# Six edge steps a batch instead of seven, with late neighbours in three chunks of four

## The edit

A batch has six steps instead of seven. Five plain steps hold two places each of all four graphs (ten places a node); the sixth holds four values for each of 64 virtual rows a graph. A node may own up to three virtual rows (chunks of four values), so 24 values are listed for each node by three searches, and the second ranking of packed virtual rows is gone. The map that spreads virtual results is the sum of three one-hot maps for the layer 1 sum; layer 3 takes a maximum over three separate maps.

```diff
-NS = 12
-NS3 = 20
-NL = NS3 - NS
-KEEP = 16
-VG = N // GB
-STEPS = 7
+NS = 10
+CHUNKS = 3
+NL = 4
+NS3 = NS + CHUNKS * NL
+KEEP = 24
+VG = 64
+VR = GB * VG
+LATE = CHUNKS * GB
+MAPS = 6 * VR
+STEPS = 6
# lists, VectorE: 4 max, 4 match_replace, 4 max a group before, and 3 max, 2 match_replace on packed rows
+                    for r in range(3):
+                        for q in range(GB):
+                            left = REST[r - 1][q] if r else g4(adj, q)
+                            nc.vector.max(top[:, q, r * 8:(r + 1) * 8], left).then_inc(s_ls["max"], 1)
+                        if r < 2:
...
+                                nc.vector.match_replace(REST[r][q], top[:, q, r * 8:(r + 1) * 8], left, 0.0)\
...
-                    nc.vector.tensor_tensor(VT[c % 4][:, 2 * N:3 * N].rearrange("p (b r) -> p b r", b=GB),
+                    nc.vector.tensor_tensor(PC[u].rearrange("p (b r) -> p b r", b=LATE),
...
# lists, GpSimd: the sum of the three maps
+                    nc.gpsimd.tensor_tensor(total, chunk[0], chunk[1], ALU.add).then_inc(s_ls["psum"], 1)
...
+                    nc.gpsimd.tensor_tensor(total, total, chunk[2], ALU.add).then_inc(s_ls["psum"], 1)
# lists, ScalarE
-                    nc.scalar.copy(VT[e % 4][:, 0:2 * N], bank(7)[:, 0:2 * N])
+                    nc.scalar.copy(VT[d % 3][:, 0:VR], bank(4)[:, 0:VR])
...
+                    nc.scalar.copy(VT[d % 3][:, 2 * VR:MAPS], bank(6, 2)).then_inc(s_ls["trc"], 1)
# layer 1, TensorE: the gather, for all steps
-                            for g in range(2):
-                                last = mm(bank(5 + g), g4(RPARTS[v][:, w3], (q // 3) * 2 + g), OHB[w][:, g * GC:(g + 1) * GC],
+                        for b in range(GB):
+                            last = mm(bank(5 + b // 2)[:, (b % 2) * 256:(b % 2 + 1) * 256], g4(RPARTS[v][:, w3], b),
+                                      OHB[w][:, b * 256:(b + 1) * 256], start=(b % 2 == 0 and w3 == 0), stop=True,
# layer 1, GpSimd: the sum over places
+                    if q == 0:
...
+                        nc.gpsimd.tensor_tensor(total, first, second, ALU.add).then_inc(s_l1["fold"], 1)
+                    elif q < STEPS - 1:
+                        nc.gpsimd.tensor_tensor(first, first, second, ALU.add).then_inc(s_l1["half"], 1)
...
+                        nc.gpsimd.tensor_tensor(out, total, first, ALU.add).then_inc(s_l1["fold"], 1)
# layer 3, TensorE and VectorE: the spread by three maps
-                        mm(bank(6), VSN, BD[1 - v], start=True, stop=True).then_inc(s_l3["un"], 1)
+                    if q >= 3 and active(T - 1, G):
...
+                        for h in range(2):
+                            at = (q - 3) * GC + h * 256
+                            last = mm(bank(6)[:, h * 256:(h + 1) * 256], VSN[:, h * N:(h + 1) * N], BDC[1 - v][:, at:at + 256],
...
-                        nc.vector.tensor_tensor(FM[1 - v], YT[1 - v], bank(6), ALU.max).then_inc(s_l3["max"], 1)
+                        nc.vector.tensor_tensor(FM[1 - v], YT[1 - v] if q == 3 else FM[1 - v], bank(6), ALU.max)\
```

More of the change, by code:

```diff
@@ L55 @@
 NW = 13
[L56 removed]
+WORK_SIZE = 18000
 LOADS = 26
@@ L245, in build @@
         s_ls = {n: sem(f"lists_{n}") for n in (
-            "max", "rep", "late", "kept", "rows", "rowsc", "rank", "rl", "ptl", "m1", "tv", "lmax", "lrep", "lkept",
-            "tr", "trc",
+            "max", "rep", "late", "kept", "rows", "rowsc", "rank", "rl", "ptl", "psum", "tr", "trc",
             "split", "parts", "lparts")}
         s_va = [sem("rows_stored0"), sem("rows_stored1")]
-        s_vm = [sem(f"maps_stored{k}") for k in range(4)]
+        s_vm = [sem(f"maps_stored{k}") for k in range(3)]
         s_l3 = {n: sem(f"l3_{n}") for n in ("c1", "r1", "c2", "c3", "pt", "ptc", "seed", "spread", "rep", "z", "mul", "run", "half", "fold", "vt", "vtc", "un", "max", "tr", "x")}
@@ L358, in by_slot, with firsts, halves @@
             return ap.rearrange("p (g a i) -> p g a i", g=n, a=1).to_broadcast([128, n, count, ap.shape[-1] // n])
[L360 to L376, removed]
+        def firsts(top):
+            return top[:, :, NS:NS3].rearrange("p g (k s) -> p k g s", s=NL)[:, :, :, 0]
+        def halves(ap, h):
+            return ap[h * VG:(h + 1) * VG, :].rearrange("r (c h n) -> r c h n", h=2, n=N)[:, :, h, :]
         def on(n):
@@ L461, in _ @@
                 sp.wait_ge(s_va[u], 16 * G)
-            for u in range(4):
-                sp.wait_ge(s_vm[u], 20 * G)
+            for u in range(3):
+                sp.wait_ge(s_vm[u], (G + 2 - u) // 3 * 80)
             sp.drain().then_inc(s_phase, 1)
@@ L468, in batch @@
                 sp.wait_ge(s_gp, clear)
[L469 to L473, removed]
+                sp.dma_start(ATV[v], late[bass.ds(T, 1), :, 0:VR].rearrange("a p n -> (a p) n")).then_inc(s_bt[v], 16)
+                for h in range(2):
+                    sp.dma_start(halves(BD[v], h), late[bass.ds(T, 1), h * VG:(h + 1) * VG, 2 * VR:3 * VR]
+                                 .rearrange("a r (c n) -> (a r) c n", n=N)).then_inc(s_bt[v], 16)
             load_squares(0, 2, 2)
@@ L481, in loads @@
                     sp.dma_start(ones_at[bass.ds(n, 1), :, :].rearrange("a p e -> (a p) e"), OHB[u]).then_inc(s_oh[u], 16)
[L482 to L486, removed]
+                if q == 0 and active(T, G):
+                    sp.wait_ge(s_l1["un"], due(T - 1))
+                    batch(T, v, 18)
                 T, q, n = edge_step(m, k + 3, 4)
@@ L535, in batch3 @@
                 def batch3(T, v):
-                    sp.dma_start(PTL[v], late[bass.ds(T, 1), :, 2 * N:3 * N].rearrange("a p n -> (a p) n"))\
+                    sp.wait_ge(s_gp, 20)
+                    sp.dma_start(PTL[v], late[bass.ds(T, 1), :, VR:2 * VR].rearrange("a p n -> (a p) n"))\
                       .then_inc(s_bt[v], 16)
[L538 to L543, removed]
+                    for h in range(2):
+                        sp.dma_start(halves(BDC[v], h), late[bass.ds(T, 1), h * VG:(h + 1) * VG, 3 * VR:MAPS]
+                                     .rearrange("a r (c n) -> (a r) c n", n=N)).then_inc(s_bt[v], 16)
                 def loads3(m, k):
@@ L601, in lists @@
                     pool.sem_inc(s_passed, 1)
[L602 to L609, removed]
+                    nc.gpsimd.tensor_copy(TOPR[c % 2].rearrange("p (k g s) -> p k g s", g=GB, s=2),
+                                          TOP[c % 3][:, :, 0:NS].rearrange("p g (k s) -> p k g s", s=2))\
+                      .then_inc(s_ls["kept"], 1)
                 def split(rows, squares, parts, rest, base, done):
@@ L697, in edges1 @@
                     pool.wait_ge(s_l1["prod"], j + 1)
[L698 to L701, removed]
-                    total = SUM.rearrange("p (g i) -> p g i", g=2)
-                    if q % 3 == 0 and q < 6:
-                        nc.gpsimd.tensor_tensor(total, one(M[w], q), other(M[w], q), ALU.add).then_inc(s_l1["fold"], 1)
-                    elif q < 6:
-                        first = one(M[w], q)
-                        nc.gpsimd.tensor_tensor(first, first, other(M[w], q), ALU.add).then_inc(s_l1["quarter"], 1)
-                        pool.wait_ge(s_l1["quarter"], T * 5 + q - q // 3)
-                        out = (total if q % 3 == 1 else
-                               Y[:, bass.ds(T * GC + (q // 3) * 256, 256)].rearrange("p (g i) -> p g i", g=2))
+                    total = by4(SUM)
@@ new lines, in edges1 @@
+                    if q < STEPS - 1:
+                        first, second = (plain(M[w])[:, :, h, :] for h in range(2))
+                    if q == 0:
+                        pool.wait_ge(s_l1["fold"], due(j))
+                        nc.gpsimd.tensor_tensor(total, first, second, ALU.add).then_inc(s_l1["fold"], 1)
+                    elif q < STEPS - 1:
+                        nc.gpsimd.tensor_tensor(first, first, second, ALU.add).then_inc(s_l1["half"], 1)
+                        pool.wait_ge(s_l1["half"], T * 5 + q)
+                        pool.wait_ge(s_l1["fold"], due(j))
+                        out = total if q < STEPS - 2 else by4(Y[:, gsl(T)])
@@ L711, in edges1 @@
                         nc.gpsimd.tensor_tensor(out, total, first, ALU.add).then_inc(s_l1["fold"], 1)
                     else:
-                        v2, v4 = (virtual(M[w])[:, :, lo:lo + 2, :] for lo in (0, 2))
-                        nc.gpsimd.tensor_tensor(v2, v2, v4, ALU.add).then_inc(s_l1["quarter"], 1)
-                        pool.wait_ge(s_l1["quarter"], T * 5 + 5)
+                        first, second = (virtual(M[w])[:, :, h * 2:h * 2 + 2, :] for h in range(2))
+                        nc.gpsimd.tensor_tensor(first, first, second, ALU.add).then_inc(s_l1["half"], 1)
@@ L834, in lists @@
[L834 to L847 removed]
+                    rl = RL[:, c * LATE:(c + 1) * LATE]
@@ L1139, in edges3 @@
                         dve.wait_ge(s_l3["mul"], j + 1)
-                        if q < 6 and q % 3:
+                        if 0 < q < STEPS - 1:
```

(125 more changed lines are left out.)

304 lines of the change are left out of this document (143 added, 161 removed).

## The program it belongs to

```python
h = relu(layernorm(x)); x = x + L0(h, adj)          # degree-normalised adj @ h @ W + b
h = relu(layernorm(x)); x = x + L1(h, adj)
#   g = exp(coeff * (adj[b,i,j] - offsets)**2)               64 radial values an edge
#   Wf = ssp(g @ W1.T + b1) @ W2.T + b2                      filter of an edge
#   y[b,i] = sum_j rf[b,j] * Wf[b,i,j] * adj[b,i,j]**2 ; two dense layers follow
h = relu(layernorm(x)); x = x + L2(h, adj)          # message passing and a GRU cell
h = relu(layernorm(x)); x = x + L3(h, adj)
#   p = h @ (W1 - W2); q = h @ W2
#   out[b,i] = max_j relu(p[b,i] + q[b,j] + b) * adj[b,i,j]
```

## Baseline

| quantity | value |
|---|---|
| median of 3 runs | 1412.58 us (1409.35 to 1414.33) |
| the profiled execution's own time, its span | 1411.92 us, 1410.1 us |
| TensorE matmul busy | 1159.3 us (82%) |
| VectorE busy | 1073.1 us (76%) |
| ScalarE busy | 889.6 us (63%) |
| GpSimd busy | 719.6 us (51%) |
| bytes moved by DMA | 146.30 MB, 104 GB/s on average |

### Profiler output for the unedited kernel

One profiled execution on the slowest core, in us unless ns is written; L12 is line 12 of the kernel. 1 busy time (PEld: TensorE's weight loads), 2 busy tenths in 40 slices (PEclk: granted clock), 3 DMA queues, 4 the chain that ended last, 5 costly groups with the idle time before them and its releaser, 6 DMA issues. The chain is left out here.

```text
span 1410.1 us, 21982 instructions
## 1 busy us (share of the span) xinstructions
PE 1159.3 (82%) x4881; PEld 571.2 (41%) x4936; DVE 1073.1 (76%) x2078; ACT 889.6 (63%) x1340; POOL 719.6 (51%) x796
## 2 busy tenths in 40 slices
PE   3456466999999999999999659999676888788876
PEld 2355353333333333333333336544362333333333
DVE  5799776788888888888887566333463999999997
ACT  2344366777777777777775347533385777777774
POOL 3467665788788888878887332076422011111110
PEclk9777778999999999999999879999798999999999
DMA  8311113554544445455552000000002343433342
GB/s 229 90 48 41 48 42 96 175 179 166 179 167 174 171 172 174 167 178 164 176 170 106 1 0 1 0 0 0 0 0 57 94 117 113 121 104 119 113 119 80
DMA packets 102642, 146.30 MB, mean 104 GB/s; under 512 B 18404, under 2 KB 57512, under 8 KB 102568
## 3 DMA queue, kind: packets, MB, share of 16 engines
q1 hardware_dynamic: 99592, 140.92, 31.2%
q10 hardware_dynamic: 2976, 4.59, 1.2%
HBM read 107.29 MB, written 38.17 MB: 103 GB/s over the span
## 5 line engine op out<-in xcount | busy, mean ns | idle before, releaser
L1552 PE MATMUL PS<-WORK,WT 128*128 128x512 f32 x448 | 220.9, 616 | 0.2 <-DVE WORK L964 0.2
L964 DVE SCALAR_TENSOR_TENSOR WORK<-PS,COLB,WORK 128x1024 f32<-128x1024 f32 x112 | 143.8, 1284 | 82.6 <-PE PS L1552 81.7
L1278 ACT ACTIVATE WORK<-PS,COLB 128x1024 f32<-128x1024 f32 x112 | 124.8, 1115 | 128.7 <-PE PS L1577 128.7
L1734 PE MATMUL PS<-WORK 128*128 128x512 bf16 x553 | 141.1, 387 | 60.7 <-ACT PS L1401 55.4
L699 POOL TENSOR_TENSOR WORK<-WORK 128x512 f32<-128x512 f32 x112 | 142.3, 1271 | 88.1 <-DVE WORK L964 88.1
L1137 DVE SCALAR_TENSOR_TENSOR WORK<-PS,WORK 128x1024 f32<-128x1024 f32 x112 | 136.9, 1222 | 27.6 <-PE PS L1734 16.8
L1238 ACT ACTIVATE WORK<-X,STAT 128x128 f32<-128x128 f32 (+1 forms) x256 | 105.6, 486 | 76.7 <-DVE STAT L893 75.8
L969 DVE TENSOR_TENSOR WORK<-PS,WORK 128x1024 f32<-128x1024 f32 x112 | 137.2, 1225 | 13.5 <-PE PS L1563 2.0
L1563 PE MATMUL PS<-WORK 128*128 128x512 bf16 x544 | 137.0, 382 | 2.2 <-POOL WORK L685 0.6
L651 POOL TENSOR_TENSOR STAT<-STAT,COLB 128x4 f32<-128x4 f32 (+1 forms) x64 | 64.8, 1012 | 143.9 <-DVE STAT L883 143.9
L1406 ACT COPY WORK<-PS 128x1024 f32<-128x1024 f32 x112 | 113.1, 1010 | 33.5 <-PE PS L1753 32.9
(11 more groups left out here) (222 smaller groups left out, 2265.6 us busy)
## 6 DMA issues: line engine op xcount, KB each, us to landing
WORK<-neighbour_squares SPq DMA_DIRECT2D x112, 512.0 KB, 3.8
one_hots<-WORK SPq DMA_DIRECT2D x112, 256.0 KB, 2.8
WORK<-one_hots SPq DMA_DIRECT2D x112, 256.0 KB, 2.6
WORK<-adj_dram SPq DMA_DIRECT2D x32, 256.0 KB, 3.1
WORK<-neighbour_parts SPq DMA_DIRECT2D x448, 3.0 KB
out_dram<-X SPq DMA_DIRECT2D x16, 256.0 KB, 2.9
late_maps<-WORK SPq DMA_DIRECT2D x16, 192.0 KB
WORK<-late_maps SPq DMA_DIRECT2D x32, 64.0 KB, 1.9
```

The source lines that it names most:

```text
L964: nc.vector.scalar_tensor_tensor(M[w], bank(3, 2), b2c, GS, ALU.add, ALU.mult).then_inc(s_l1["prod"], 1)
L1278: nc.scalar.activation(SP[w], bank(1, 2).rearrange("p (g e) -> p g e", g=2), ACT.Exp, bias=b1c)\
L1552: last = mm(bank(3 + g), WT[:, W2, :], SP[w][:, g, :], start=True, stop=True)
L1734: last = mm(bank(2 * u + g), g4(QPARTS[v][:, w], (q // 3) * 2 + g), OHB[u][:, g * GC:(g + 1) * GC], start=False, stop=True, skip_group_che ...
```

## A guess before measuring

It took TensorE to bound layer 1's edge steps and VectorE layer 3's, with VectorE busy 71 of 80 us in the lists: 1412.6 - 71 - 27 + 24, about 1339 us, between 1314 and 1366.

## Measured

The edit saved 4.0% of the run time.

The changed kernel took 1354.97 us (median of 4 runs, 1352.44 to 1356.23) against 1410.96 us before (4 runs): a ratio of 0.960, 95% interval 0.957 to 0.963, or 56 us less. The forecast was 1339 us.

The account below looks back on a forecast made before the run.

Parts of the forecast that it names:

- Layer 1, forecast -71 us: Layer 1's edge steps: one 4.60 us step less in 16 batches, -74 us, plus 3 us for the late sums' added transpose.
- The forecast's strongest rival: Layer 1: GpSimd's sums slow VectorE's products, steps 4.6 to 5.5 us; lists grow 40 us; about 1440 us; slower: chance 0.03.
- Layer 3, forecast -27 us: Layer 3's edge steps: VectorE saves 32 us in all; two more spreads a batch on TensorE reduce this to -27 us.
- The step that failed: Layer 3, bound by VectorE: product and folds go, two 0.68 us maxima come, saving 2.0 us a batch.
- The lists, forecast +24 us: Lists beside the first two layers: 29 us more VectorE work, a wait gone, map stores grown; counted as +24 us.
- The failing step: Lists: VectorE, busy 71 of 80 us, gains searches, net one max and a larger comparison, some 1.8 us a group.
- a saved wait for the old second ranking and larger stores: Lists: the old second ranking's wait goes and stores of the maps grow; neither was given its own size.
- The layers between: Stretch from layer 1's edge steps to layer 3's first product; the forecast had 0 us for it.

## Looking back

### Why the prediction held in its sum and missed in two terms

The main cause of the 56 us is the number of edge steps in layer 1. TensorE works without a gap there, at 4.6 us a step, and 16 batches lose one step each of seven. With seven steps put back, and all the rest of the change kept, the kernel took 1471.1 us, 116 us more than the change: layer 1 alone grew by 73.9 us (16 x 4.62) and layer 3's steps by 38.3. Put the other way, the new lists and the three maps cost some 59 us, and the missing step pays 116.

**Layer 1, forecast -71 us, measured -73.** The forecast priced a step by the distance of two steps in TensorE's timeline and asked whether twelve narrow gathers cost more than six wide ones. They did not: 1.47 us against 1.46. The forecast's strongest rival had GpSimd's sums slow a step to 5.5 us. GpSimd's two wide sums a step (1.27 and 2.14 us on average) stayed behind TensorE, and two steps in a row start 4.62 us apart.

**Layer 3, forecast -27 us, measured -12.** Layer 3's late rows, which hold the edges beyond a node's ten places, are brought back to their nodes by a product on TensorE, the spread, and VectorE takes a maximum over its result; the change has three of these a batch instead of one. The step that failed took the saving of VectorE's work (2.0 us a batch) for the saving of time, less 5 us in all. VectorE's work did fall, even by 2.5 us a batch (the wide fold that is left takes 0.69 us, where the forecast had priced the one that goes at 1.09, the mean of the two before): its busy share went from 226.5 us of 240 to 193.1 of 225 in the steady part, with a batch of 20.04 us before and 19.09 after. The batch itself fell by 0.95 us only, since VectorE's idle time rose from 1.1 to 2.7 us a batch. It now waits for spread products, 36 us over the stage, where it waited 2. The three spreads run one after another through one PSUM bank, and each sits behind a gather (the products that fetch a neighbour's features) in TensorE's order. After the last product nothing hides them, and the tail grew from 11 to 18 us. With a single spread a batch the kernel took 1330.0 us, 25 us less, about the 22 us of work in the 32 maxima that go. VectorE still waited 1.3 us a batch for the one spread left, so its waits may well be a matter of where the spread stands in TensorE's order as well as of how many there are. An earlier place for it wasn't tried.

**The lists, forecast +24 us, measured +34.** The failing step took VectorE, busy 71 us of 80, as the engine that sets the pace, and so priced its extra work (1.8 us a group) and little else. VectorE's list work grew by some 20 us over the groups' busy times, less than the 29 priced, and yet the stage grew by 34: VectorE's work alone didn't set the length of the new lists. Leaving out the third search, 39 us of VectorE's work, moved the start of layer 1's edge steps by 7 us only, and the kernel by 3. Leaving out the six transposes and the wide copy for the separate maps, and half of the maps' stores with them, moved it by 13 us beside a single spread, with VectorE's work unchanged. On top of that the search was worth 8 us, and leaving out one of GpSimd's two additions (12 us of work) 7 more.

Part of the 7 and the 13 goes with TensorE's clock. In the changed kernel the granted clock was 0.50 (1.2 GHz) over the last 10 us of the stage, and the last four passes that make layer 1's input, up to the start of its edge steps, took 13.0 us. Without the separate maps it was 1.00 (2.4 GHz) there and they took 9.2. So the maps cost 9 us before this tail and 4 in it, and the search by itself 4 before it and 3 in it. The kernel before took 10.5 us for these four passes, so 2.5 of the 34 us lie in this tail.

The three edits on top of each other make 28 us, but they don't divide the 34: the search that was left out is four maxima and four replacements a group, of which the change had added, net, one and two. What the runs show is that list work on TensorE, ScalarE and GpSimd, standing in the queues of layers 0 and 1, held the stage beside VectorE's. The forecast did mention a saved wait for the old second ranking and larger stores, but had no term for that.

The layers between gave 5.8 us that the forecast didn't have. With seven steps put back they took 306.5 us, against 302.0 with six and 307.8 before, so most of it goes with the step; over the kernels with six steps they took 300.7 to 304.9. Why they gain is not shown.

The sum came out 16 us too low: 10 us for the lists and 15 for layer 3, less 2 for layer 1 and 6 for the layers between, which leaves about 17. Two of its four terms were off by 10 and 15 us the same way, and the time stayed within the range of 1314 to 1366 us because the range was wide enough for both and the other two ran against them.

### What to carry to other kernels

Price a stage by the engine that has no gap in it: there a step less is worth its whole distance, here 4.6 us each. Where every engine has gaps, the busiest one need not be the limit, and work added to any in-order queue can hold back what stands behind it: 39 us taken from VectorE were worth 7 to 8 here and 12 us taken from GpSimd also 7. Before such a gain is put down to the work taken away, look at the granted clock on both sides. And when work leaves the limiting engine, ask whether what replaces it makes that engine wait for another: in layer 3 more than half of VectorE's saved work came back as waits, most of them for the spread.

### What the runs showed of the hardware

An operation of VectorE that takes 0.17 us can take 1.28 us beside GpSimd. With the separate maps and the third search left out, a scalar addition on 4 columns (L868) starts at 150.09 us, just after a subtraction of GpSimd, and ends at 151.37, when GpSimd's next operation (L626) ends:

```profile
150.01 0.66 POOL L604 TENSOR_TENSOR WORK<-WORK 4x256 bf16<-4x256 f32 x1
150.09 1.28 DVE L868 TENSOR_SCALAR STAT<-STATB 128x4 f32<-128x4 f32 x1
150.63 0.71 POOL L626 TENSOR_TENSOR WORK<-WORK 128x256 f32<-128x256 f32 x1
151.29 0.16 DVE L870 TENSOR_SCALAR STAT<-STATB 128x4 f32<-128x4 f32 x1
```

In the steady part of the lists the mean of this operation went from 0.17 us before to 0.33 after. The Trainium skill (SBUF — State Buffer, section "Who interferes with whom") says that VectorE and GpSimd share a pair of ports, and that where a VectorE instruction uses that pair, the engine that came first holds it for its whole instruction while the other blocks. The trace agrees with blocking, by the 1.28 us above, and here for two of GpSimd's operations in a row; whether this operation uses the shared pair, no run here shows.

The same spread product, four pieces of 256 columns, took 1.13 us in layer 3's steady part, where the granted clock was 1.00 (2.4 GHz), and 2.07 us in the tail between 1339 and 1350 us, where it was 0.50 (1.2 GHz) and TensorE had idled between short products. So the three serial spreads cost nearly twice as much where nothing hides them. The end of the lists shows the same: eight products of layer 1's input took 2.08 us at a granted clock of 0.50 and 1.16 at 1.00. The timeline of the kernel's tail, after:

```profile
1339.66 2.07 PE L1756 MATMUL PS<-WORK 128*128 128x256 f32 x4 [0.46 <-ACT WORK L1400]
1341.77 0.69 DVE L1148 TENSOR_TENSOR WORK<-WORK,PS 128x512 f32<-128x512 f32 x1 [3.64 <-PE PS L1756]
1342.60 2.04 PE L1756 MATMUL PS<-WORK 128*128 128x256 f32 x4 [0.87 <-DVE WORK L1148]
1344.68 0.69 DVE L1148 TENSOR_TENSOR WORK<-WORK,PS 128x512 f32<-128x512 f32 x1 [2.23 <-PE PS L1756]
```
